# Pauses between all scatters, routing and destinations in other iterations, and a third sum fetched beside the last tiles

**Profiler page.** How to read it: one execution, slowest core, us unless ns; L and a number is a source line. 1 busy time by engine, 2 the same in 40 slices (tenths; PEclk the granted TensorE clock), 3 DMA queues, 4 the chain that set the end, 5 groups by cost and what they waited for, 6 DMA issues and landing times.

```text
span 618.4 us, 11702 instructions
## 1 busy us (share of the span) xinstructions
PE 463.4 (75%) x3088; PEld 349.2 (56%) x3089; DVE 344.1 (56%) x1022; ACT 208.9 (34%) x610; POOL 391.7 (63%) x404
## 2 busy tenths in 40 slices
PE   2997986986788474632033999999899999999964
PEld 2895664754455352310012877787787787777633
DVE  5974789777576834621011555555555555555347
ACT  3443465323234320100000554444444444444300
POOL 7560000487877878677730688888888888888810
PEclk9996899579778757666555999999999999999995
DMA  7239130172236227234467577788788778884065
GB/s 210 79 133 351 48 128 29 30 231 87 76 81 223 79 64 271 76 90 119 121 206 180 102 140 140 137 146 141 139 144 142 139 139 143 138 142 95 1 227 198
DMA packets 64792, 82.94 MB, mean 134 GB/s; under 512 B 14272, under 2 KB 53824, under 8 KB 64756
## 3 DMA queue, kind: packets, MB, share of 16 engines
q1 hardware_dynamic: 35252, 52.14, 27.4%
q0 software_dynamic: 27200, 27.98, 26.1%
q10 hardware_dynamic: 2304, 2.37, 1.4%
HBM read 42.67 MB, written 43.93 MB: 140 GB/s over the span
## 4 chain that ended last, share of the span: by engine, by line
PE 23%; issue 21%; POOL 17%; DMA 12%; DVE 12%; another core or an unknown queue 9%; ACTq 2%; ACT 2%; POOLq 1%; SPq 0%; DVEq 0%
POOL slots L364 9%; DMA sums<-ysb,tin 9%; PE ps L1059 7%; POOL sums L389 4%; PE ps L1073 3%; DVE rden L627 2%; PE ps L823 2%; POOL pause L370 2%; PE ps L1050 2%; ACTq L493 2%; DMA fin<-sums 2%; PE ps L988 1%; DVE prob L601 1%; PE ps L941 1%
## 5 line engine op out<-in xcount | busy, mean ns | idle before, releaser
L389 POOL DMA_INDIRECT sums<-ysb,tin x132 | 204.9, 1552 | 69.3 <-ACT ysb L512 33.0
L364 POOL DMA_INDIRECT slots<-xr,dest x128 | 127.8, 998 | 46.8 <-issue 28.7
L1059 PE MATMUL ps<-w_all,hts 128*128 x528 | 137.6, 383 | 8.2 <-issue 5.1
L1059 PEld LDWEIGHTS ps<-w_all,hts 128*128 128x128 f32 x528 | 99.7, 191 | 25.8 <-issue 12.6
L760 DVE COPY hts<-ps 128x256 f32<-128x256 f32 x132 | 56.0, 425 | 80.9 <-PE ps L1050 61.9
L512 ACT ACTIVATE ysb<-ps 128x256 f32<-128x256 f32 x132 | 50.6, 383 | 101.8 <-DMA sums<-ysb,tin 96.0
L1073 PE MATMUL ps<-w_all,ats 128*128 x264 | 83.4, 398 | 0.2 <-ACT ats L504 0.2
L1050 PE MATMUL ps<-cst,tin 128*128 128x128 f32 x264 | 51.6, 278 | 11.6 <-DMA tin<-slots 9.8
L769 DVE SCALAR_TENSOR_TENSOR act_t<-opened_t,tin,ps 128x128 f32<-128x128 f32 x132 | 45.9, 348 | 20.9 <-DVE opened_t L764 12.8
L498 ACT ACTIVATE opened_t<-ps 128x128 f32<-128x128 f32 x132 | 36.3, 275 | 53.7 <-PE ps L1059 44.8
L1050 PEld LDWEIGHTS ps<-cst,tin 128*128 128x128 f32 x264 | 36.6, 142 | 29.1 <-issue 16.7
(11 more groups left out here) (156 smaller groups left out, 687.2 us busy)
## 6 DMA issues: line engine op xcount, KB each, us to landing
tin<-slots SPq DMA_DIRECT2D x132, 144.5 KB
w_all<-w_exp SPq DMA_DIRECT2D x3, 2304.0 KB
fin<-sums SPq DMA_DIRECT2D x12, 400.0 KB
sums<-pad SPq DMA_DIRECT2D x2, 1664.0 KB, 8.3
w_all<-w_exp SPq DMA_DIRECT2D x1, 2688.0 KB
slots<-pad SPq DMA_DIRECT2D x17, 144.5 KB, 2.3
slots<-pad ACTq DMA_DIRECT2D x16, 144.5 KB
sums<-ysb,tin POOLq DMA_INDIRECT x132
```

The costliest lines, as they stand in the source:

```text
L364: pool.indirect_dma_start(slots[:], bass.IndirectOffsetOnAxis(ap=dest[:, B % XR, r:r + 1], axis=0), xr[:, B % XR, :], None).then_inc(rows_ ...
L389: pool.indirect_dma_start(sums[j % NSUM][:], bass.IndirectOffsetOnAxis(ap=tin[:, j % RING, ID:ID + 1].bitcast(U32), axis=0), ysb[:, j % YR ...
L1059: last = t.matmul(ps[:, 2 + s % 2, 0:2 * FI].rearrange("p (t n) -> p t n", t=2), hts[:, s % 2, k, :], w[:, k], start=(k == 0), stop=(k == ...
```

**Old kernel.**

| what | value |
| --- | --- |
| median of three runs | 616.83 us |
| profiled execution | 620.36 us |
| its span, first to last instruction | 618.4 us |
| granted TensorE clock, mean | 0.857 of full speed |
| busy, TensorE / its weight loads | 463.4 us (75%) / 349.2 us (56%) |
| busy, GpSimd | 391.7 us (63%) |
| busy, VectorE | 344.1 us (56%) |
| busy, ScalarE | 208.9 us (34%) |
| the chain that ended last, by engine | PE 23%, issue 21%, POOL 17%, DMA 12%, DVE 12%, unknown 9% |

**Task.**

```python
x = x + attention(layernorm(x), ctx)      # 16 heads of 16, causal, so the first 100 of 361 context rows count
h = layernorm(x)                          # 1600 rows
scores = sigmoid(h @ gate_w.T)            # 32 experts
# of sc = scores + gate_bias: the 4 best of 8 groups, in them the 8 best experts
# weights: their scores, divided by their sum, times 2.5
routed = sum over the 8 experts e of a row: weight * ((silu(h @ w_gate[e].T) * (h @ w_up[e].T)) @ w_down[e].T)
shared = (silu(h @ sh_gate.T) * (h @ sh_up.T)) @ sh_down.T
out = x + routed + shared
```

**Change tried.**

`TWO` is 123: tiles 0 to 122 keep three sums, the last nine alternate between sums 0 and 1. The pause stands behind every scatter. A batch is scattered behind `row_numbers` of the fourth batch after it, not the fifth. Routing of pair p moves from iteration 2p + 6 to 2p + 5 and behind the scaling, TensorE's positions with it; reading the positions and writing the destinations move from 2p + 7 to 2p + 6; the shift goes to the end of the iteration. SyncE reads the first addresses before it waits for scatters and padding. The third sum is fetched in eight pieces of 200 KB to `x_all`, each behind one of the adds of tiles 123 to 130; sum 1 and then sum 0 follow. VectorE adds the third to the second and then the second to the first. ScalarE's last round is written out. (Cut: declarations, and the three lines that only move `route(5)` to `destinations(5)` ahead on TensorE and VectorE behind the loop.)

```diff
+TWO = TILES - 9
+sum_of = lambda j: j % NSUM if j < TWO else (j - TWO) % 2
+additions = lambda a, j: sum(sum_of(i) == a for i in range(j))
...
@@ sync
-            for b in range(XR):
-                sp.wait_ge(rows_out[b], 16 * TOPK * (NB // XR))
-            sp.wait_ge(pads_out, 16 * NE)
-            sp.wait_ge(pad_out0, 16)
             sp.wait_ge(table_ready, 2)
...
-            tile_loads(0)
+            first = places(0)
+            sp.wait_ge(pads_out, 16 * NE)
+            sp.wait_ge(pad_out0, 16)
+            for b in range(XR):
+                sp.wait_ge(rows_out[b], 16 * TOPK * (NB // XR))
+            tile_loads(0, first)
             with sp.Fori(1, ROUNDS) as q:
-                tile_loads(q)
+                tile_loads(q, places(q))
...
+            def sum_load(a, to):
+                sp.wait_ge(added[a], 16 * additions(a, TILES))
+                for g in range(NG):
+                    sp.dma_start(to(g), of_group(sums[a], g)).then_inc(fin_in[a][g], 16)
+
+            sp.wait_ge(added[2], 16 * additions(2, TILES))
+            for n in range(2 * NG):
+                a = sum_of(TWO + n)
+                sp.wait_ge(added[a], 16 * additions(a, TWO + n + 1))
+                two = slice(2 * n, 2 * n + 2)
+                sp.dma_start(x_all[:, two, :], sums[2][0:T, :].rearrange("(s b) d -> s b d", b=NB)[:, two, :]).then_inc(fin_in[2][n // 2], 16)
             sp.wait_ge(yt_psum, TILES)
-            for a in range(NSUM):
-                sp.wait_ge(added[a], 16 * (TILES // NSUM))
-                for g in range(NG):
-                    sp.dma_start(fin[:, g, a], of_group(sums[a], g)).then_inc(fin_in[a][g], 16)
+            sum_load(1, lambda g: fin[:, g, 1])
+            sum_load(0, lambda g: fin[:, g, 0])
@@ gpsimd
-                    if B < 10:
-                        if B or r:
-                            pool.wait_ge(paused, TOPK * B + r)
-                        pool.memset(pause[:], 0.0).then_inc(paused, 1)
+                    if B or r:
+                        pool.wait_ge(paused, TOPK * B + r)
+                    pool.memset(pause[:], 0.0).then_inc(paused, 1)
...
-                if B >= 5:
-                    rows_to_experts(B - 5)
-            for B in range(NB - 5, NB):
+                if B >= 4:
+                    rows_to_experts(B - 4)
+            for B in range(NB - 4, NB):
                 rows_to_experts(B)
...
+                a = sum_of(j)
                 if j >= NSUM:
-                    pool.wait_ge(added[j % NSUM], 16 * (j // NSUM))
+                    pool.wait_ge(added[a], 16 * additions(a, j))
@@ scalar
-            with a.Fori(1, ROUNDS) as q:
+            with a.Fori(1, ROUNDS - 1) as q:
                 for s in range(RING):
                     turn(q, s)
+            for s in range(RING):
+                turn(ROUNDS - 1, s)
@@ vector
                 differences(i)
                 if i >= 2:
                     residual(i - 2)
-                if i >= 6 and i % 2 == 0:
-                    route(i // 2 - 3)
-                if i >= 2:
-                    shift(i - 2)
                 if i >= 1:
                     v.wait_ge(pv_psum, i)
-                    if i >= 7 and i % 2 == 1:
-                        positions_read((i - 7) // 2)
+                    if i >= 6 and i % 2 == 0:
+                        positions_read(i // 2 - 3)
                     outputs_scaled(i - 1)
-                if i >= 7 and i % 2 == 1:
-                    destinations((i - 7) // 2)
+                if i >= 6 and i % 2 == 0:
+                    destinations(i // 2 - 3)
+                if i >= 5 and i % 2 == 1:
+                    route((i - 5) // 2)
+                if i >= 2:
+                    shift(i - 2)
...
-            for a in range(1, NSUM - 1):
-                for g in range(NG):
-                    sum_added(a, g)
-            sum_added(NSUM - 1, 0)
+            for g in range(NG):
+                v.wait_ge(fin_in[2][g], 32)
+                v.wait_ge(fin_in[1][g], 16)
+                v.tensor_tensor(fin[:, g, 1], fin[:, g, 1], x_all[:, g * BG:(g + 1) * BG, :], ALU.add).then_inc(fin_part, 1)
+
+            def sums_added(g):
+                v.wait_ge(fin_part, g + 1)
+                v.wait_ge(fin_in[0][g], 16)
+                v.tensor_tensor(fin[:, g, 0], fin[:, g, 0], fin[:, g, 1], ALU.add).then_inc(fin_sum, 1)
+
+            sums_added(0)
             for g in range(NG):
                 if g + 1 < NG:
-                    sum_added(NSUM - 1, g + 1)
+                    sums_added(g + 1)
@@ tensor
-                if B >= 6 and B % 2 == 0:
-                    positions(B // 2 - 3).then_inc(pos_psum, 1)
+                if B >= 5 and B % 2 == 1:
+                    positions((B - 5) // 2).then_inc(pos_psum, 1)
```

More of the change, by code:

```diff
@@ L181, in block_kernel @@
         part.close()
-        fin = top.enter_context(nc.sbuf_tensor("fin", [S, NG, NSUM, BG, D], F32))
+        fin = top.enter_context(nc.sbuf_tensor("fin", [S, NG, 2, BG, D], F32))
         y_out = top.enter_context(nc.sbuf_tensor("y_out", [P, NG, KC, TG], F32))
@@ L224, in block_kernel @@
         yt_psum = sem("yt_psum"); yt_ready = sem("yt_ready"); added = [sem(f"added{i}") for i in range(NSUM)]
-        fin_in = [[sem(f"fin_in{a}{g}") for g in range(NG)] for a in range(NSUM)]; fin_sum = [sem(f"fin_sum{a}") for a in range(NSUM)]; fin_psum = sem("fin_psum")
+        fin_in = [[sem(f"fin_in{a}{g}") for g in range(NG)] for a in range(NSUM)]; fin_part = sem("fin_part"); fin_sum = sem("fin_sum"); fin_psum = sem("fin_psum")
         y_ready = sem("y_ready"); y_stored = sem("y_stored")
@@ L292, in _, with places, tile_loads @@
                 sp.dma_start(slots[bass.ds(at, P), :], pad[:]).then_inc(pads_out, 16)
-            for b in range(XR):
-                sp.wait_ge(rows_out[b], 16 * TOPK * (NB // XR))
-            sp.wait_ge(pads_out, 16 * NE)
-            sp.wait_ge(pad_out0, 16)
             sp.wait_ge(table_ready, 2)
-            def tile_loads(q):
-                at = loaded(sp, tab[0:1, 1, bass.ds(q * RING, RING)], 0, DUMMY)
+            def places(q):
+                return loaded(sp, tab[0:1, 1, bass.ds(q * RING, RING)], 0, DUMMY)
+            def tile_loads(q, at):
                 for s in range(RING):
@@ L386, in _ @@
                 pool.wait_ge(yt_ready, j + 1)
+                a = sum_of(j)
                 if j >= NSUM:
-                    pool.wait_ge(added[j % NSUM], 16 * (j // NSUM))
-                pool.indirect_dma_start(sums[j % NSUM][:], bass.IndirectOffsetOnAxis(ap=tin[:, j % RING, ID:ID + 1].bitcast(U32), axis=0),
+                    pool.wait_ge(added[a], 16 * additions(a, j))
+                pool.indirect_dma_start(sums[a][:], bass.IndirectOffsetOnAxis(ap=tin[:, j % RING, ID:ID + 1].bitcast(U32), axis=0),
                                         ysb[:, j % YR, :], None, compute_op=ALU.add, bounds_check=SINK - 1,
-                                        oob_is_err=False).then_inc(added[j % NSUM], 16)
+                                        oob_is_err=False).then_inc(added[a], 16)
         @block.scalar
@@ L507, in rows_done @@
                 a.wait_ge(yt_psum, j + 1)
-                if not (isinstance(j, int) and j < YR):
+                if not isinstance(j, int):
                     back = s - YR
                     a.wait_ge(added[back % NSUM], 16 * (q * (RING // NSUM) + back // NSUM + 1))
+                elif j >= YR:
+                    n = sum_of(j - YR)
+                    a.wait_ge(added[n], 16 * additions(n, j - YR + 1))
                 a.activation(ysb[:, s % YR, :], ps[:, 6 + s % 2, 0:D], ACT.Copy).then_inc(yt_ready, 1)
@@ L699, in _ @@
                     residual(i - 2)
+                if i >= 1:
+                    v.wait_ge(pv_psum, i)
+                    if i >= 6 and i % 2 == 0:
+                        positions_read(i // 2 - 3)
+                    outputs_scaled(i - 1)
                 if i >= 6 and i % 2 == 0:
-                    route(i // 2 - 3)
+                    destinations(i // 2 - 3)
+                if i >= 5 and i % 2 == 1:
+                    route((i - 5) // 2)
                 if i >= 2:
                     shift(i - 2)
-                if i >= 1:
-                    v.wait_ge(pv_psum, i)
-                    if i >= 7 and i % 2 == 1:
-                        positions_read((i - 7) // 2)
-                    outputs_scaled(i - 1)
-                if i >= 7 and i % 2 == 1:
-                    destinations((i - 7) // 2)
             def shared_gate(n):
@@ L723, in _ @@
             residual(14)
+            v.wait_ge(pv_psum, NB)
+            positions_read(5)
             outputs_scaled(15)
+            destinations(5)
             shift(14)
-            route(5)
             residual(15)
@@ L729, in _ @@
             shared_gate(0)
-            positions_read(5)
-            destinations(5)
             route(6)
@@ L1007, in _ @@
             logits(13, 4, TG)
-            t.wait_ge(ot_ready, NB)
```

(3 more changed lines are left out.)

**Effect.** Run time went down by 4.0%.

The changed kernel took 592.5 us in the median of four runs (592.32 to 597.16) against 617.4 for the kernel before: a ratio of 0.9601, 95% interval 0.9535 to 0.9668. The prediction said 601.0 us and a range of 587 to 615. Run again on another chip it took 593.45 us, ratio 0.9617 (0.9593 to 0.9642). The profiled execution has a span of 590.5 us.

What follows compares the result with a forecast made beforehand. Gapless GpSimd scatters were taken to delay handovers, so late padding held up the first tile load. Terms -14.9 (first tile load), +1.4 (last nine tiles) and -2.3 (end) sum to -15.8: 616.83 to 601.0 us, range 587 to 615.

Steps and rivals of the forecast that it cites:

- First scatter: GpSimd's first scatter, after the reordered routing and destinations: start at 107 us, 10 us earlier.
- Pairs: First ten scatter batches: 26.7 us per pair of batches instead of 27.3, 133.5 us for five pairs.
- the rival with destinations in time: Scatter pairs: TensorE's handover comes inside the batch, pairs shrink to 24.2 us; total 588.5 us, chance 0.17.
- the 0.6 that I took off: Scatter pairs: 0.6 us for GpSimd's power leaves the 3.1 us wait for destinations in each pair.
- Last 48 transfers: Scatters from batch 10 on, now paused: 70.5 us to the last one's start, including about 2 for the seventh pair's destinations.
- Behind the last scatter: From last scatter to first tile load: 7.6 us instead of 19.2, as transfer 1.0, landing 3.63, late handover 3.
- The rival with trailing padding: Behind the scatters: padding stays late, leaving 18.4 us behind the last scatter; total 611.8 us, chance 0.24.
- The tiles: Expert tiles ahead of the last nine: same work, only started earlier, 0 us.
- Last nine tiles: Last nine expert tiles on two sums: pieces make adds land later, +0.2 us over seven tiles, +1.4 us.
- the estimate of +2.5 by that rule: Last nine tiles: if a piece holds an add for its whole 0.79 us, +2.5 us in place of +1.4.
- The end: Final sums: first final add moves from 606.01 to 603.7, -2.3 us, with VectorE rather than a fetch late next.
- The slower rival: Scatter pairs: VectorE's odd half outlasts the batch, so GpSimd waits for the variance; total 624.3 us, chance 0.12.

Runs made afterwards that it cites:

- e5: Changed kernel with the third sum's eight pieces fetched behind the last tile's TensorE work, not beside the last nine tiles: 600.1 us, ratio 0.962.
- e1: Kernel before with the pause behind every transfer and nothing else changed: 612.9 us, ratio 0.986.
- e12: Kernel before, old order, with pauses of 288 elements instead of 176 in its first ten batches: 626.5 us, ratio 1.014.
- e2: Changed kernel with pauses only behind the transfers of the first ten batches: 598.5 us, ratio 0.966.
- e4: Changed kernel with the old end and three sums, plus eight unread 200 KB fetches from x beside the last nine tiles: 600.5 us, ratio 0.966.
- e6: Changed kernel with a pause behind every second transfer only: 621.9 us, ratio 1.002.
- e7: Changed kernel with pauses of 16 elements per row instead of 176: 630.1 us, ratio 1.017.
- e8: Changed kernel with pauses of 288 elements per row instead of 176: 599.2 us, ratio 0.962.
- e9: Changed kernel with pauses of 232 elements in the first ten batches, 176 in the next four, none in the last two: 589.3 us, ratio 0.956.
- e10: Changed kernel with pauses of 288 elements in the first ten batches, 176 in the next four, none in the last two: 593.0 us, ratio 0.960.
- e3: Changed kernel with the old end: all 132 tiles over three sums, no pieces beside the last tiles: 601.0 us, ratio 0.966.

**Why the prediction was right, and where it was off.**

The forecast named the right mechanism and the right direction, and was 8.5 us too slow. On the profiles' scale 618.4 - 15.8 = 602.6 us stood against 590.5: 12.1 us, of which 3.5 is the profile of before, which lies that much above its median. By stages, the first scatter comes 10 to 11 us earlier at equal clock, the pairs take some 5 us less, the last 48 transfers and the load together 8, and the end nothing.

*First scatter*, 107 forecast, 103.0 measured. The term was -10 against a profile whose start was slow. The granted clock of TensorE between 50 and 72 us (its levels are half and full speed, 1.2 and 2.4 GHz) in the kernel before, the changed one and e5, which has the changed loop (columns: stretch, length, busy time of each engine, clock, DMA share, GB/s):

```profile
50.00:72.00 22.00, 18.37 (x197) 13.19 (x200) 14.31 (x24) 10.09 (x22) 0.17 (x1) 0.69 0.64 226
```

```profile
50.00:72.00 22.00, 18.00 (x244) 13.06 (x248) 17.70 (x30) 11.58 (x25) 0.65 (x2) 0.84 0.64 227
```

```profile
50.00:72.00 22.00, 18.34 (x194) 12.90 (x192) 14.21 (x24) 9.73 (x22) 0.00 (x0) 0.69 0.65 228
```

At 0.69 the first scatter starts at 117.0 in the old order and 106.6 in the new (e5): -10.4. At 0.84 it is 114.0 (e1) and 103.0: -11.1. So the edit's term was right, and 3 to 4 us of the 14.1 are the clock of one execution. In the two profiles of the changed loop TensorE's busy time in the stretch is nearly the same, but it gets 194 matmuls done at 0.69 and 244 at 0.84.

*Pairs*, 26.7 forecast, 25.8 measured, 25.3 to 26.9 over six profiles of the changed loop, mean 26.2. The timeline of the changed kernel around two breaks, and that of the kernel before around one:

```profile
124.98 0.23 DVE L702 TENSOR_TENSOR rt<-ps,ebase 100x64 f32<-100x64 f32 x1 [2.70 <-remote]
...
126.88 0.15 POOL L373 IOTA xr<- 100x1 int32 x1
...
151.62 0.15 POOL L373 IOTA xr<- 100x1 int32 x1
...
151.91 0.23 DVE L702 TENSOR_TENSOR rt<-ps,ebase 100x64 f32<-100x64 f32 x1 [2.68 <-remote]
```

```profile
168.19 0.15 POOL L357 IOTA xr<- 100x1 int32 x1
...
168.91 0.16 DVE L622 SCALAR_TENSOR_TENSOR nmr<-mv,rstd 100x1 f32<-100x1 f32 x1 [5.44 <-POOL rstd L359]
```

In the pairs that wait 2.6 us (scatters at 154.85 and 207.30) VectorE gets TensorE's handover 0.3 us behind GpSimd's break, as forecast. In the others it comes ahead of the break (124.98, break at 126.88): the rival with destinations in time is half true. In the kernel before, both causes stood together: by the trace's semaphore events TensorE's update came at 168.41 us, and VectorE went on at 168.91, behind the power. Without the power the wait is some 0.5 us shorter, which is what the waiting pairs show (2.55 and 2.60 against 3.04), so the 0.6 that I took off was sound. What I did not see is that the power's chain makes all of the 3.04 us even where no handover is late (e12).

*Last 48 transfers*, 70.5 forecast, 68.9 measured. The 2 us for the seventh pair's destinations did not come: as the other handovers there, it was in time.

*Behind the last scatter*, 7.6 forecast, 3.1 measured: the largest mis-sized term. The row of the chain holds the transfer and its landing in 2.83 us, where I took 1.0 + 3.63 (an add's); and the 3 us for one more late handover did not come, since nothing but SyncE follows. The step itself, that pauses take the lateness away and so the padding out of the end, was right: e1 shows it by itself. The rival with trailing padding fell. e2, however, shows that 6.6 us of the 8.1 come without the new pauses (80.0 to 73.4, with them 71.9), which no case of mine had.

*The tiles*, 0 forecast, +1.0 measured (first tile load to add 123, 240.6 against 239.6 us). In e1, which changes nothing there, they took 242.2, so an effect of the edits can't be told from this.

*Last nine tiles*, +1.4 forecast, +2.4 measured, 2.7 to 3.3 in the other runs. The sign was right, the size was short and its terms were not those that acted. I had an add land in 3.63 us alone and 4.11 beside a piece (by the semaphore events of the kernel before, the 3.63 is one add whose last increment of sixteen came 0.9 us behind the others); here they took 2.72 us and, held up, 4.0 to 4.3 (in the changed kernel run again 545.01 to 549.28 and 551.96 to 555.99). I also left out the restart: an add that had waited for the one before it on its sum starts some 0.8 us behind that one's landing (changed: 557.36 to 558.17; again: 549.28 to 550.10). The chain's 0.17 us from 551.16 (548.44 + 2.72) to 551.33 is no such wait: the add at 548.44 went to the other sum. So 2.72 + 0.81 = 3.53 us fit into two steps of 1.86, and 4.17 + 0.81 = 4.98 us do not, though they fit into the three steps that three sums leave (5.58). The loss is not 0.2 us at each of seven tiles: in the changed kernel two of the eight steps took 2.89 and 3.02 us, the others 1.86 to 1.96. The Trainium skill (DMA: Bandwidth & Descriptors, section Queues, rings and completion order) has the increment wait for every earlier write of the same DMA engine, from any queue. That a piece which shares nothing with the add delays it (e4) agrees; the estimate of +2.5 by that rule came near the measured +2.4 by luck, for the delay seen, some 1.4 us, is longer than the piece's 0.79 us that it was made from, and it fell on two steps instead of seven.

*The end*, -2.3 forecast, -2.0 measured. I said VectorE would stand ahead of the final add, not a fetch. They nearly tie, and the fetch was last: VectorE ended at 577.66 (572.98 + 4.68) and the fetch at 578.03. The two terms of the third sum's edit together were forecast at -0.9 us and measured +0.4: it gained nothing.

*The slower rival* did not occur, but e6 and e7 are what it describes: there GpSimd waits 22.3 us in 4 and 29.7 in 3 times (103 to 232 us) for VectorE's variance, as the handovers ahead of VectorE's half are late. It decided in both kernels with less gap.

**What to carry to other kernels.**

A stream of transfers from one engine can set the pace of engines that have nothing to do with it; look for waits that end just as the stream breaks, although the work awaited was done long before. Then the stream's best speed is not its fastest: here a memset of 0.13 us behind each transfer of 1 us gave pairs of 33.1 us, one of 0.26 us 25.3 to 26.9, one of 0.31 us 25.4, and one of 0.36 us 26.2. Whether GpSimd could just as well stand idle in the gap was not tried. Before a term is taken from one profile, compare the granted clock of that stretch: 3 us of a 14 us gain were the clock's.

**What the runs showed of the hardware.**

- With GpSimd's indirect transfers in a row, the longest wait of ScalarE's L467 for a TensorE result depends on the memset between them: 19.1 us at 0.13 us, 7.1 at 0.26, 3.5 at 0.31, 2.7 at 0.36. From 0.26 to 0.31 us the sum of such waits in 129 us falls from 57.6 to 3.5. What inside the chip holds the handovers back no run here shows.
- The lateness is in the semaphore update, not in the engine that waits: in e7 it is recorded 10.3 us behind the matmul that makes it (145.45 to 155.74).
- TensorE's own instructions are held back as well. In e7's timeline above the sixteen matmuls of L951 come in groups of one to six, from 138.96 to 145.45 us; in e8 sixteen run in one go of 1.56 us (from 117.60).
- An indirect add that has waited for the one before it on its sum starts some 0.8 us behind that one's landing (0.81 and 0.82 us in the two cases above, 0.80 in e9: 546.21 to 547.01).
- The clock of TensorE between 50 and 72 us differs from one execution to another of the same loop: means of 0.61 (e10), 0.69 (e5), 0.77 (e3) and 0.84 (changed), with first scatters at 106.8, 106.6, 104.9 and 103.0 us.
